# Two narrow cross attentions: small tables loaded earlier, and the first unit's peak products in groups of four with two-bank reads

## What was changed

The loads of `bv` (2 KB) and `sel` (64 KB) are issued right after the value weights, ahead of the context chunks and of the stores of the query parts; TensorE waits for both, with the value weights, on one semaphore before the first value product. In the first phase the 64 peak products of the first unit are made four at a time, once in each visit, and go in pairs to two alternating pairs of PSUM banks; the vector engine takes both maxima of a pair in one operation over two banks. The first products of the second unit wait until all these reads are done. The other units are as before.

```diff
             sp.dma_start(wv[:, :, :], d[pre + "_w3"][0][:, 2]).then_inc(wv_here, 16)
+            sp.dma_start(bv[:, :], d[pre + "_bvT"]).then_inc(wv_here, 16)
+            sp.dma_start(sel[:, :], d["sum_rows"]).then_inc(wv_here, 16)
             for j in range(CRING):
                 context(j)
             sp.wait_ge(q_act, 3 * KC)
             for c in range(KC):
                 sp.dma_start(qscratch[:, c]...).then_inc(scratch_out, 16)
-            sp.dma_start(bv[:, :], d[pre + "_bvT"]).then_inc(wv_here, 16)
-            sp.dma_start(sel[:, :], d["sum_rows"]).then_inc(wv_here, 16)
...
+        def wide_banks(x):
+            return psm[:, 0:2, :] if x % 2 == 0 else pss[:, 0:2, :]
...
+            def first_products(x):
+                if x == 0:
+                    pe.wait_ge(kh_in[0], 32)
+                    pe.wait_ge(masked, 2)
+                if x == 1:
+                    pe.wait_ge(q_act, 3 * KC)
+                if x >= 2:
+                    pe.wait_ge(wide_read, x - 1)
+                j, qt, h = peak_of(2 * x)
+                for r in range(2):
+                    i = nc.tensor.matmul(wide_banks(x)[:, r, :], QM[64 * r:64 * r + 64, 0, h, qt * P:(qt + 1) * P],
+                                         KH[64 * r:64 * r + 64, 0, j * 512:(j + 1) * 512], start=True, stop=True)
+                i.then_inc(wide, 1)
...
             for n in range(NV):
-                products(0, n * NP // NV, (2 * n + 1) * NP // NV // 2)
+                first_products(2 * n)
+                first_products(2 * n + 1)
...
                 first_values(n, 0)
-                products(0, (2 * n + 1) * NP // NV // 2, (n + 1) * NP // NV)
                 first_values(n, 1)
             products(1, 0, LATE)
...
+            def read_first_peaks(x):
+                j, qt, h = peak_of(2 * x)
+                dve.wait_ge(wide, x + 1)
+                nc.vector.reduce_max(pk[:, 0, h * QT + qt::2 * QT, j], wide_banks(x), AX).then_inc(wide_read, 1)
+                if x == NP // 2 - 1:
+                    dve.wait_ge(wide_read, NP // 2)
+                    nc.vector.reduce_max(mx[:, 0, :], pk[:, 0, :, :], AX).then_inc(peak, 1)
...
-            read_peaks(0, 0, NP)
+            for x in range(NP // 2):
+                read_first_peaks(x)
```

More of the change, by code:

```diff
@@ L924, in narrow_attention @@
     names = ("w_here wv_here q_mm q_act part1 part2 sel_mm sel_in masked masked_more scratch_out qs_in kh_in0 kh_in1 ks_in0 ks_in1 v_in0 v_in1 cleared ones_rows ones_in "
-             "c_here0 c_here1 c_here2 c_here3 v_mm v_ev v_out0 v_out1 v_out2 turn turn_read peak scored exps averaged o_copied chain").split()
+             "c_here0 c_here1 c_here2 c_here3 v_mm v_ev v_out0 v_out1 v_out2 turn turn_read wide wide_read peak scored exps averaged o_copied chain").split()
     with Tensors(nc) as u, stage(nc, *[pre + "_" + n for n in names]) as (block, *sems):
         (w_here, wv_here, q_mm, q_act, part1, part2, sel_mm, sel_in, masked, masked_more, scratch_out, qs_in, kh_in0, kh_in1, ks_in0, ks_in1, v_in0, v_in1, cleared,
-         ones_rows, ones_in, c_here0, c_here1, c_here2, c_here3, v_mm, v_ev, v_out0, v_out1, v_out2, turn, turn_read, peak, scored, exps, averaged, o_copied, chain) = sems
+         ones_rows, ones_in, c_here0, c_here1, c_here2, c_here3, v_mm, v_ev, v_out0, v_out1, v_out2, turn, turn_read, wide, wide_read, peak, scored, exps, averaged, o_copied, chain) = sems
         kh_in, ks_in, v_in, c_here, v_outs = (kh_in0, kh_in1), (ks_in0, ks_in1), (v_in0, v_in1), (c_here0, c_here1, c_here2, c_here3), (v_out0, v_out1, v_out2)
@@ L1054, in products @@
                     pe.wait_ge(kh_in[n % 2], 32 * (n // 2 + 1))
-                    if n == 0:
-                        pe.wait_ge(masked, 2)
-                    elif n < NU:
+                    if n == 1:
+                        pe.wait_ge(wide_read, NP // 2)
+                    if n < NU:
                         pe.wait_ge(masked, n + 2)
```

## What the kernel has to compute

```python
q = (query @ Wq.T + bq).reshape(b, -1, NUM_HEADS, D_HEAD)
k = (key @ Wk.T + bk).reshape(b, -1, NUM_HEADS, D_HEAD)
v = (value @ Wv.T + bv).reshape(b, -1, NUM_HEADS, D_HEAD)
attn = jnp.einsum('bqhd,bkhd->bhqk', q, k) * scale
attn = jax.nn.softmax(attn, axis=-1)
out = jnp.einsum('bhqk,bkhd->bqhd', attn, v).reshape(b, -1, D_MODEL)
return out @ Wo.T + bo
```

## Baseline

| what | value |
|---|---|
| time, median of 3 runs | 3688.89 us (3686.14 to 3690.83) |
| span of the profiled execution | 3677.2 us |
| TensorE (PE) busy | 3396.7 us, 92% |
| VectorE (DVE) busy | 2126.4 us, 58% |
| ScalarE (ACT) busy | 1525.3 us, 41% |
| TensorE waits for the `sel` table | 5.8 us once in L2x, 6.2 us once in L3x |
| context chunks of L2x, issue to landing | 4.0 / 8.1 / 12.9 us (least, median, longest of 8) |
| granted clock, 2286 to 2292 us, 2292 to 2300, 2300 to 2343.5 | 0.54, 0.50, 1.00 of full speed |
| DMA share, 2300 to 2343.5 us | 0.83 |

### Profiler output for the unedited kernel

The page is one execution under the profiler, slowest core; times in us unless marked ns, Lnnn a source line. Parts: engine busy times, 40 slices in busy tenths (PEclk is TensorE's granted clock), DMA queues, the critical chain, the costliest instruction groups (busy, mean ns, idle before and its releaser), DMA issues. The chain is left out here.

```text
span 3677.2 us, 56678 instructions
## 1 busy us (share of the span) xinstructions
PE 3396.7 (92%) x22589; PEld 2130.7 (58%) x22608; DVE 2126.4 (58%) x3378; ACT 1525.3 (41%) x2294; POOL 904.2 (25%) x665
## 2 busy tenths in 40 slices
PE   8989898999999999999967888999988889999899
PEld 5855695655656556565634576444455644445575
DVE  4335313555555555555468621999855279995654
ACT  2335211424334243343355522466745137665621
POOL 1032001426345163452517512000011120000430
PEclk9999999999999999999988999999999989999999
DMA  5358562000000100000097533756500386550010
GB/s 190 105 188 273 186 249 84 7 6 5 7 1 1 61 7 9 4 4 1 12 241 281 206 143 120 190 117 121 101 26 24 124 226 125 117 106 22 1 48 36
DMA packets 228860, 346.91 MB, mean 94 GB/s; under 512 B 104176, under 2 KB 177584, under 8 KB 223984
## 3 DMA queue, kind: packets, MB, share of 16 engines
q1 hardware_dynamic: 228208, 342.16, 32.1%
q0 software_dynamic: 384, 1.05, 0.1%
HBM read 257.15 MB, written 86.02 MB: 93 GB/s over the span
## 5 line engine op out<-in xcount | busy, mean ns | idle before, releaser
L1421 POOL TENSOR_TENSOR L1x_acc<-L1x_acc,L1x_pr 128x512 f32<-128x512 f32 x256 | 418.0, 1633 | 135.7 <-ACT L1x_pr L1605 117.4
L1605 ACT ACTIVATE L1x_pr<-L1x_pss 128x1024 f32<-128x1024 f32 x272 | 278.4, 1024 | 288.2 <-PE L1x_pss L1515 280.5
L1651 DVE TENSOR_TENSOR L1x_acc<-L1x_acc,L1x_pr 128x512 f32<-128x512 f32 x256 | 255.4, 997 | 213.2 <-ACT L1x_pr L1605 209.4
L1234 DVE TENSOR_REDUCE L3x_pk<-L3x_psm 128x1 f32<-128x512 f32 x512 | 328.8, 685 | 25.9 <-PE L3x_psm L1063 19.4
L1234 DVE TENSOR_REDUCE L2x_pk<-L2x_psm 128x1 f32<-128x512 f32 x512 | 328.8, 685 | 20.7 <-PE L2x_psm L1063 14.1
L1211 ACT ACTIVATE L3x_pr<-L3x_pss 128x1024 f32<-128x1024 f32 x256 | 248.1, 1021 | 106.3 <-PE L3x_pss L1106 106.0
L1211 ACT ACTIVATE L2x_pr<-L2x_pss 128x1024 f32<-128x1024 f32 x256 | 248.1, 1021 | 102.0 <-PE L2x_pss L1106 101.8
L1629 DVE TENSOR_REDUCE L1x_pk<-L1x_psm 128x2 f32<-128x1024 f32 x144 | 168.0, 1167 | 211.1 <-PE L1x_psm L1453 211.1
L1515 PE MATMUL L1x_pss<-L1x_Q,L1x_K 64*128 64x256 f32 x2176 | 279.3, 376 | 0.0
L1479 PE MATMUL L1x_pss<-L1x_w,L1x_cT 128*128 128x256 f32 x1088 | 257.5, 387 | 0.0
L1474 PE MATMUL L1x_pss<-L1x_cT,L1x_w 128*128 128x512 f32 (+1 forms) x576 | 256.4, 584 | 0.5 <-DMA L1x_cT<-normed_context 0.5
(11 more groups left out here) (742 smaller groups left out, 6126.7 us busy)
## 6 DMA issues: line engine op xcount, KB each, us to landing
f0e_wt<-in_f_pieces SPq DMA_DIRECT2D x10, 3072.0 KB, 11.5
offset_rows<-s_rows SPq DMA_DIRECT2D x32, 768.0 KB, 5.8
L2x_KS<-L2x_key_parts SPq DMA_DIRECT2D x24, 1024.0 KB, 12.8
L3x_KS<-L3x_key_parts SPq DMA_DIRECT2D x24, 1024.0 KB, 12.8
s_add<-offset_rows SPq DMA_DIRECT2D x32, 512.0 KB, 7.5
n_cT<-in_ctxT SPq DMA_DIRECT2D x32, 512.0 KB, 4.6
f1e_wt<-in_f_pieces SPq DMA_DIRECT2D x8, 2048.0 KB, 12.7
L2x_key_parts<-n_kst SPq DMA_DIRECT2D x32, 384.0 KB, 2.8
```

The costliest lines, as they stand in the source:

```text
L1234: nc.vector.reduce_max(pk[:, n % 2, h * QT + qt, j:j + 1], psm[:, x % 3, :], AX).then_inc(turn_read, 1)
L1421: i = nc.gpsimd.tensor_tensor(acc[:, n, 1, :, :], acc[:, n, 1, :, :], pr[:, A % RING, :, 1, :], ALU.add)
L1605: nc.scalar.activation(pr[:, A % RING, :, :, :].rearrange("p h e q -> p (h e q)"), pss[:, x:x + 2, :].rearrange("p h n -> p (h n)"), ACT.E ...
L1651: i = nc.vector.tensor_tensor(acc[:, n, 0, :, :], acc[:, n, 0, :, :], pr[:, A % RING, :, 0, :], ALU.add)
```

## Expected

The prediction took a late table load to bind the phase's start, and both TensorE and VectorE to be near their limit afterwards: 4.7 + 1.9 - 0.5 = 6.1 us a layer, 12 us in both, giving 3677 us, range 3671 to 3684.

## Measured

The kernel needs nearly the same time, 0.47% less.

The kernel after took 3667.74 us (median of 4 runs, 3666.05 to 3670.45), the kernel before 3687.51 us beside it (4 runs): 19.8 us between the medians. The ratio of the two is put at 0.9953 with a 95% interval of 0.9941 to 0.9965, which is 17 us less (13 to 22). Timed once more with the last batch of experiments, the same kernel gave 0.9935 (0.9921 to 0.9949). The forecast was 12 us less, 3677 us, range 3671 to 3684: the direction was right, the gain was forecast too small, and the time lies outside the range.

The account below looks back on a forecast made before the run.

Parts of the forecast that it names:

- The wait for the table: Start of the first phase, both cross attentions: TensorE waits for late sel; tables issued before chunks save about 4.7 us a layer.
- The steady stretch: First phase's 16 visits: TensorE and VectorE both near their limit; visit 2.77 to 2.65 us, saving 1.9 us a layer.
- the change between kinds of matmul: Steady visits: TensorE saves perhaps 0.1 to 0.2 us by doing its four products together.
- The loop of banks: Steady visits: with two pairs of banks, second pair waits until about 3.05 us after the previous visit's first; 2.7 us each.
- Given back: Before the second unit: waiting for all reads gives back about 0.5 us a layer.
- The rest of the chain: Behind the phase: last value store, its reload and the second unit's 12 peaks move with the phase's end.
- The slower side: Steady visits: TensorE waits, 3.1 us instead of 2.77; chunks save only 3.5 us; 3693 us; chance 0.04 slower by over 0.2%.

Follow-up runs that it names:

- groups of six: Kernel after with a third pair of banks, six peak products then twelve value matmuls a round; 3664.9 us, ratio 0.9934 to the kernel before.

## Review

### Why the prediction was wrong

**What made the kernel faster.** Two gains of about the same size. The first value product no longer waits for a small table (with the table loads moved alone, the two attention stages took 9.6 us less). And TensorE goes half as often from peak products to value matmuls and back (with that and the new reads alone they took 8.3 us less). Together they gave 17.5 us in the trace, and the whole kernel went from 3687.5 to 3667.7 us, ratio 0.9953 (0.9941 to 0.9965).

**The wait for the table: right.** The forecast said that TensorE would start the value products 4.7 us earlier in each layer, bounded by the first context chunk. It was 5.4 and 4.3 us. The bound was partly another one: in the kernel after TensorE waited 0.8 us for the chunk in one layer, in the other the copies of the picked queries came last. That the wait mattered and not the order of the loads was shown with the tables late again but off that wait: the first value product came at 17.3 and 16.9 us after the stage's first load, against 22.3 us before the change.

**The steady stretch: this step failed.** The forecast said that VectorE's one-bank reads and TensorE were both near their limit, that two pairs of banks would hold the visit at 2.65 to 2.7 us, and that 0.12 us in each of 16 visits, 1.9 us, would be saved in each layer. The visit fell to 2.54 us, and the run of value products became 4.2 and 4.6 us shorter. In the kernel before, TensorE alone was the limit. With two-bank reads but products in twos as before, a half visit took 1.38 us, exactly as before the change, while VectorE waited for TensorE. With products in fours but one-bank reads, the run of value products was 3.3 and 3.5 us shorter than before, and the whole kernel took 3667.0 us, as much as the kernel after. So the grouping brought most of it, and the wide reads about 1 us a layer on top of the grouping and nothing without it. The forecast took a row of eight reads that is 5.44 us long as VectorE at its limit. The row joins reads over short gaps: they came in pairs of 1.29 us every 1.38 us, and such reads can start 0.60 us apart, 1.20 us for a pair.

**The price that the forecast had too low: the change between kinds of matmul.** Four, eight and twelve value matmuls in a row took 1.06, 1.92 and 2.79 us, that is 0.215 us each and 0.20 us once; pairs of products took 0.22 us each and 0.10 us once. A round from products to values and back costs 0.30 us, and the change removes one in each visit. The forecast allowed 0.1 to 0.2 us for it and then let the loop of banks take most of that away. With products that use all 128 rows the 0.20 us vanish (eight value matmuls in 1.73 us), so the cost belongs to the change between 64-row pairs and all rows, and not to that between bf16 and fp32.

**The loop of banks: the right form, wrong sizes.** The forecast reckoned that the second pair of a visit can follow 3.05 us after the first pair of the visit before, and the next visit 2.3 us after that: 2.7 us a visit. The trace has 2.84 and 2.24 us, which gives the 2.54 us measured. The two reads start 1.14 us apart and not 1.23, and from the end of the second to the next pair of products it is 0.05 us (2321.42 to 2321.47) and not 0.2. TensorE waits only 0.08 us a visit for a bank, so 0.22 us of the round's 0.30 remain.

**How the 4.2 us come about.** The 14 visits between the first and the last give 0.23 us each, 3.2 us. The first, at half clock in both kernels, took 4.07 us instead of 4.59. In the last, the second pair of products now comes ahead of its values, 0.5 us. Only the first of these three terms was in the forecast, at half its size. (L3x, with 4.6 us, was not taken apart in this way.)

**Given back: right.** The forecast had 0.5 us a layer for the wait before the second unit; from the last value product to the first scores it was 0.6 and 0.3 us more.

**The rest of the chain moved along, as forecast,** but with little to spare. TensorE already waited 0.3 us for the reloaded values, and with a run of value products 2.4 to 3.0 us shorter still (groups of six) it waited 2.1 us.

**The slower side did not come.** TensorE waits 0.08 us for a bank in a visit, not 0.3 or more.

### What to carry to other kernels

Where two kinds of matmul with different row tiles alternate, price the change itself: take the length of a stretch of n at two values of n from the trace, and what is left at n = 0 is the cost of changing. Whether an engine is the limit is read from the starts of single instructions, in narrow windows: a merged row of the timeline hides short gaps, and recorded durations can be longer than the distance at which the instructions can follow each other. Undoing one half of the change at a time settled it here in two runs. A wait that names several loads is paid for the last of them, so keep small tables that are needed late off the semaphore of the first product.

### What the runs showed of the hardware

- A 64-row weight load was not taken under a running 128-row matmul, nor a 128-row one under 64-row products (0.33 and 0.23 us without a load at each change, 0.30 us more for a round), whereas 128-row bf16 loads ran under 128-row fp32 matmuls (the load 0.22 us ahead of its product, eight value matmuls in 1.73 us).
- VectorE's reads from PSUM start before the recorded end of the one before: 0.60 us apart at 0.68 us each for one bank, 1.14 us apart at 1.23 us each for two.
- Where the clock falls wanders from run to run of one kernel. In the two profiles of the kernel after, L3x had its first value product at 18.0 and at 20.2 us; in the later one the granted clock was 0.71 from 8 to 12 us, during the query projection, and 1.00 there in the other. That is half of the gain of moving the tables, so stages were compared piece by piece.
- Idle matmuls of 128 by 128 in waits of 0.6 to 0.8 us kept the granted clock at 1.00 from the first value product to the last in both layers, where it fell to 0.50 in the first visit without them. Where it fell before they began (in two of the four kernels with them, to 0.50 from 12 to 14 us after the first load of L3x), it was back at 1.00 by the first value product.
